# Depthwise convolution of the feed-forward layer as matmuls with diagonal weights

## The chip, the cores and the metric

The kernel runs on one core of one Trainium2 chip. The metric is the device time of one execution in microseconds (us). Three runs of the kernel before took 442.48 us in the median (442.3 to 443.04). The profile is of one more execution, which took 443.42 us; the recorded span in it is 441.6 us long, so 1.8 us lie around the span.

## The reference, cut to what matters

A small vision transformer: patches of 32 images become 37 tokens of 256 numbers each, then come a segment attention, a quantised feed-forward layer with a convolution along the tokens, a causal attention, and a mixture of eight experts. The change touches the feed-forward layer:

```python
def bit_linear(x, w):                       # both rounded: x to 8 bits a row, w to -1, 0, 1
    xq = x + jax.lax.stop_gradient(act_quant(x) - x)
    wq = w + jax.lax.stop_gradient(weight_quant(w) - w)
    return jnp.einsum('bsd,hd->bsh', xq, wq)
def depthwise_conv1d(x_bcl, w, b):          # 3 taps, one filter a channel, zero padding of 1
    y = jax.lax.conv_general_dilated(x_bcl, w, window_strides=(1,), padding=[(1, 1)],
        dimension_numbers=('NCH', 'OIH', 'NCH'), feature_group_count=x_bcl.shape[1])
    return y + b[None, :, None]
h = bit_linear(x, w1)                       # 256 -> 1024
h = depthwise_conv1d(h.transpose(0, 2, 1), conv_w, conv_b)
h = jax.nn.silu(h.transpose(0, 2, 1))
return bit_linear(h, w2)                    # 1024 -> 256
```

So each of the 1024 hidden channels is, along the tokens of an image, left tap times the token before, plus middle tap times the token itself, plus right tap times the token after, plus a bias, and then goes through SiLU.

## The kernel before, in words

The 32 images are worked in four groups (g = 0 to 3) of 8 images, T = 296 tokens each. The hidden channels lie on the 128 partitions, in HC = 8 parts (m = 0 to 7), so a part of one group is a tile of 128 x 296 numbers. All engines run programs of their own that are written out in one order: the table ORDER lists the steps with a lag each, and in each period each engine goes through the table once and does a step with lag n for group "period minus n". Steps named a_ belong to the first attention (lag 0 or 1), b_ to the feed-forward layer (1 or 2), c_ to the second attention and the routing (2 or 3), s_ are done once. An engine never overtakes in its own order; it waits on semaphores, one per kind of event (`need(engine, event, group, how many)`). Because of the lags, TensorE has matmuls of the three stages between each other: while group g is in the feed-forward layer, group g+1 is projected for the first attention and group g-1 is in the second.

The parts of the feed-forward layer that matter, with lines of the kernel before:

- TensorE, `hidden` (L659 to L669), called by b_f1a for parts 0 to 2, by b_f1b for 3 to 5 and by b_f1c for 6 and 7: two bf16 matmuls a part, into two PSUM banks by turns (psB bank 0 and 1).
- VectorE, `convolved` (L1145): multiplies the part by deqB and writes it into hpad (L1153), a ring of RING = 5 padded tiles; then adds the left tap (L1160) one part and the right tap (L1165) two parts later to yc. Both read two tiles of SBUF.
- ScalarE, `convolved` (L893): the middle tap with the bias, from hpad to yc (L899), and SiLU from yc to v (L905).
- VectorE, b_amax (L1181): the largest value of each token over all of v, once the eight SiLUs are done. The quantisation of v and the second matmul (L700) hang on it.
- Between these, TensorE does c_cols3 and a_cols (L551, transposes), c_yv (L713), c_v (L721), a_proj and a_proj2 (L598), c_sc (L731, L733) and a_prod (L608). VectorE waits for c_sc (L1226) and then makes the products of the first attention (L1056, L1057), and only then comes to L1181.
- GpSimd works out the reciprocal roots of the layer norms (L432, L434), adds a bias row (L442) and makes diagonal tiles out of ident (L451, L458). It begins with the tables of constants; blkno and eno, two of them, serve the plan of the experts at the end.

After the four groups the experts run over 26 blocks of 128 tokens (from about 330 us). Their scratch tiles bw lie on yc, and hTe lies on hpad.

## Time and profile before

| | |
|---|---|
| median of 3 runs | 442.48 us |
| profiled execution, and its span | 443.42 us, 441.6 us |
| TensorE matmul busy | 332.8 us, 75% |
| VectorE busy | 282.7 us, 64% |
| ScalarE busy | 124.0 us, 28% |
| GpSimd busy | 122.1 us, 28% |
| stretch of group 0's hidden parts | 68 to 95 us |
| of group 1, 2, 3 | 122 to 147, 181 to 206, 241 to 263 us |
| experts | from about 330 us to the end |

Times in the rows are microseconds from the span's start. The share of busy time is a mean over stages with different limits; a change to one stage is read from that stage. A matmul of fp32 operands leaves two records in the profile, one of bf16 operands one: c_yv has four matmuls a group, and L713 shows eight records. The records of matmuls overlap: each one's length holds the time in which the result drains, so what a run of matmuls takes from the engine is read from the start of the next one, or from the chain of waits, in which pieces do not overlap.

### The profile page before, as it was taken

To read this page: it belongs to the slowest core of one execution; us is meant where nothing else is said; L and a number is where in the kernel's file an instruction comes from. 1 tells how busy PE (TensorE), PEld (TensorE's weight loads), DVE (VectorE), ACT (ScalarE), POOL (GpSimd) and SP (SyncE) were. 2 spreads that over 40 slices of the span, in tenths; PEclk is the share of its full clock that TensorE was granted. 3 is DMA by queue.
4 is the path that set the end of the run, shared out by engine and by line. 5 is a ranking of instruction groups with operands and counts; after the bars stand their busy time and mean duration, and the time that the engine had idled before them with its cause. 6 is when DMAs were issued, how large, how long until landed. Compare 5 with 4: busy or idle time off the path is not lost.

```text
span 441.6 us, 6583 instructions
## 1 busy us (share of the span) xinstructions
PE 332.8 (75%) x1788; PEld 270.0 (61%) x1789; DVE 282.7 (64%) x892; ACT 124.0 (28%) x254; POOL 122.1 (28%) x146
## 2 busy tenths in 40 slices
PE   0989696846989569898583836574648999999993
PEld 0676574545768358677462525452417999999992
DVE  3069456887789788797886687603713556666662
ACT  1013004810168010492101750011003333333320
POOL 7020014010320201382105502261330243444444
PEclk9988587775999558996557875686586999999998
DMA  8899982000099000013910201020112344444433
GB/s 276 305 313 335 336 257 85 1 0 1 1 370 447 28 1 1 0 42 106 323 49 4 53 0 30 0 56 21 25 41 73 50 73 62 71 73 74 69 48 36
DMA packets 32468, 45.67 MB, mean 103 GB/s; under 512 B 5965, under 2 KB 29690, under 8 KB 31802
## 3 DMA queue, kind: packets, MB, share of 16 engines
q1 hardware_dynamic: 23238, 37.11, 25.4%
q0 software_dynamic: 7968, 5.92, 9.3%
q10 hardware_dynamic: 1236, 2.33, 1.6%
q8 instruction: 11, 0.18, 0.2%
q14 instruction: 15, 0.12, 0.1%
HBM read 22.17 MB, written 23.14 MB: 103 GB/s over the span
## 4 chain that ended last, share of the span: by engine, by line
PE 34%; DVE 29%; DMA 15%; issue 12%; POOLq 4%; POOL 3%; ACT 2%; ACTq 1%; SPq 0%; DVEq 0%
DMA out_rows<-front,yrow 10%; PE psA L562 5%; DVE vmax L1181 4%; DMA inb<-in_inb 3%; PE psA L598 3%; PE psB L700 3%; POOLq L494 3%; PE psA L638 3%; PE psB L713 2%; DVE lnst L1021 2%; PE psB L721 2%; PE psB L745 2%; DVE v L1191 2%; POOL dispatched L480 2%; PE psB L667 1%
## 5 line engine op out<-in xcount | busy, mean ns | idle before, releaser
L500 POOL DMA_INDIRECT out_rows<-front,yrow x26 | 40.3, 1550 | 72.4 <-DVE front L1378 35.9
L789 PEld LDWEIGHTS psB<-xT,v 128*128 128x128 f32 x416 | 52.3, 198 | 3.0 <-ACT xT L967 1.7
L789 PE MATMUL psB<-xT,v 128*128 128x128 f32 x416 | 52.9, 282 | 0.9 <-ACT xT L967 0.9
L798 PE MATMUL psA<-mw,hpad 128*128 x208 | 49.5, 381 | 0.8 <-DVE hpad L1367 0.8
L432 POOL TENSOR_SCALAR lnv<-lnmv 111x3 f32<-111x3 f32 x16 | 3.8, 235 | 149.3 <-DVE lnmv L1024 149.3
L562 PE MATMUL psA<-tokw,front 128*111 128x256 f32 (+1 forms) x144 | 33.2, 391 | 11.7 <-DMA mw<-in_posr 11.7
L798 PEld LDWEIGHTS psA<-mw,hpad 128*128 128x128 f32 x208 | 37.5, 190 | 5.5 <-issue 1.4
L480 POOL DMA_INDIRECT dispatched<-xs,slotu x24 | 33.8, 1407 | 15.5 <-DVE slotu L1296 8.8
L562 PEld LDWEIGHTS psA<-tokw,front 128*111 128x111 f32 (+1 forms) x144 | 24.8, 173 | 18.9 <-issue 11.4
L1367 DVE TENSOR_SCALAR hpad<-psB,mb 128x128 f32<-128x128 f32 x104 | 29.3, 344 | 6.1 <-PE psB L789 5.2
L963 ACT ACTIVATE v<-mw 128x1024 f32 x26 | 27.5, 1057 | 18.6 <-issue 18.6
L1352 DVE SCALAR_TENSOR_TENSOR gate<-front,bres 128x1 f32<-128x1 f32 x26 | 5.7, 219 | 40.8 <-issue 29.7
L598 PE MATMUL psA<-xT,fusw 128*128 128x320 f32 x96 | 30.0, 470 | 0.0
L967 ACT ACTIVATE xT<-psA 128x256 f32<-128x256 f32 x26 | 10.0, 383 | 58.8 <-PE psA L780 58.8
L598 PEld LDWEIGHTS psA<-xT,fusw 128*128 128x128 f32 x96 | 19.6, 209 | 8.1 <-issue 2.2
L458 POOL TENSOR_SCALAR diag<-ident,qsc 111x111 f32<-111x111 f32 x12 | 6.8, 575 | 61.5 <-DVE qsc L1123 61.5
L886 ACT ACTIVATE xq<-xnB,magic,qsc 111x256 f32<-111x256 f32 (+1 forms) x12 | 6.3, 590 | 58.7 <-DVE qsc L1123 58.7
L1153 DVE TENSOR_TENSOR hpad<-psB,deqB 128x296 f32<-128x296 f32 x32 | 14.4, 458 | 9.3 <-PE psB L667 9.0
L899 ACT ACTIVATE yc<-hpad,convb,convw 128x296 f32<-128x296 f32 x32 | 19.5, 627 | 2.7 <-DVE hpad L1153 2.4
L608 PEld LDWEIGHTS psA<-headsel,front 128*128 128x128 f32 x144 | 19.3, 217 | 1.2 <-DVE front L1057 0.7
L608 PE MATMUL psA<-headsel,front 128*128 128x4 f32 x144 | 19.0, 269 | 0.2 <-DVE front L1057 0.2
L1181 DVE TENSOR_REDUCE vmax<-v 128x296 f32<-128x2368 f32 x4 | 18.8, 4700 | 0.0
(239 smaller groups left out, 652.8 us busy)
## 6 DMA issues: line engine op xcount, KB each, us to landing
dispatched<-padrow SPq DMA_DIRECT2D x5, 2470.0 KB, 21.4
mw<-in_mw SPq DMA_DIRECT2D x2, 4096.0 KB, 18.3
front<-in_pat SPq DMA_DIRECT2D x4, 888.0 KB, 5.2
front<-dispatched SPq DMA_DIRECT2D x26, 130.0 KB, 2.3
out_rows<-padrow SPq DMA_DIRECT2D x1, 3328.0 KB
mw<-in_w1f SPq DMA_DIRECT2D x1, 1024.0 KB, 9.4
mw<-in_w2f SPq DMA_DIRECT2D x1, 1024.0 KB, 10.6
front<-in_mb SPq DMA_DIRECT2D x1, 1024.0 KB, 6.1
```

Of the source, the lines that this page charges most:

```text
L480: p.indirect_dma_start(out=disp, out_offset=bass.IndirectOffsetOnAxis(ap=slotu[g % 2][0:n, k, i:i + 1], axis=0), in_=xs2[g % 2][0:n, i, :] ...
L500: p.indirect_dma_start(out=out, out_offset=bass.IndirectOffsetOnAxis(ap=yrow[:, q:q + 1], axis=0), in_=yb[:, j, :], in_offset=None, comput ...
L562: ins = mm(row_slot(psA, i, 2), pat[:, c, COL[i]:COL[i] + ROWS[i]], tokw[:, c, :], start=(c == 0), stop=(c == FC - 1))
L598: ins = mm(psA[:, bank, 0:TP], fusw[:, c, o * 128:(o + 1) * 128], xT40[:, c, :], start=(c == 0), stop=(c == DC - 1))
L608: ins = mm(psA[:, 0, o:o + 4], prod[:, r, c, off:off + 128], headsel[:], start=True, stop=True)
L789: ins = mm(psB[:, j, f * 128:(f + 1) * 128], w1s[:, j, c, f * 128:(f + 1) * 128], xbT[:, j, c, :], start=(c == 0), stop=(c == DC - 1))
L798: ins = mm(psA[:, 2 + j, 0:D], hTe[:, j, f, :], mw2[:, bass.ds(e, 1), f, :], start=(f == 0), stop=(f == FFC - 1))
L899: inc(A(dst, hpad[:, m % RING, :, 1:S + 1], ACT.Identity, bias=convb[:, m:m + 1], scale=convw[:, m, 1:2]), "cact")
L963: inc(A(w1s[:, j], mw1[:, bass.ds(e, 1), :, :], ACT.Copy), "w1_in")
L1153: inc(d.tensor_tensor(hpad[:, m % RING, :, 1:S + 1], psB[:, (m + 1) % 2, 0:T].rearrange("p (n s) -> p n s", s=S), deqB[:].rearrange("p (n ...
L1181: inc(d.tensor_reduce(vmax[:], v[:].rearrange("p m t -> p t m"), AX, ALU.max, apply_absolute_value=True), "vmaxs")
L1367: inc(d.tensor_scalar(hTe[:, j, f, :], psB[:, j, f * 128:(f + 1) * 128], mb1[:, bass.ds(e, 1), f], 0.0, ALU.add, ALU.max), "hTs")
```

## The change

The three taps become three fp32 matmuls that add up in one PSUM bank. For every part and tap there is a diagonal weight tile of 128 x 128 (convd), made once by GpSimd in a new step s_taps: 24 products of ident with a column of convw. TensorE does the taps of part m-1 behind the first matmuls of part m, and there is a new call of `hidden`, b_f1d, for the last part. The first matmuls now have one PSUM bank (psB bank 1) and the convolution the other (bank 0). ScalarE's SiLU reads that bank and adds the bias; its middle-tap instruction goes, and VectorE's two tap instructions go. The ring hpad has 4 tiles. yc goes, and the scratch of the experts' plan moves onto convd; blkno and eno become small rows that are read repeatedly.

```diff
-RING = 5
+RING = 4
 ORDER = ... "c_v:2 b_f1c:1 a_proj:0 s_taps:0 b_f1d:1 c_sc:2 a_proj2:0 a_prod:0 b_amax:1 ..."
-        yc = sb("yc", [128, RING, T])
+        convd = sb("convd", [128, HC, 3, 128])
...
@@ GpSimd, after a_ln of group 0
+            def s_taps(g):
+                pool.wait_ge(w_ffn, N_FFN)
+                for m in range(HC):
+                    for k in range(3):
+                        ins = p.tensor_scalar(convd[:, m, k, :], ident[:], convw[:, m, k:k + 1], None, ALU.mult)
+                ins.then_inc(taps, 1)
...
@@ TensorE, hidden(g, lo, hi)
                 for m in range(lo, hi):
-                    if m == 1:
-                        need(pe, "deqBs", g)
-                    if m >= 2:
-                        need(pe, "deq", g, m - 1)
-                    for c in range(DC):
-                        ins = mm(psB[:, (m + 1) % 2, 0:T], w1q[:, c, m * 128:(m + 1) * 128], xqT[:, c, :],
-                                 start=(c == 0), stop=(c == DC - 1))
-                    inc(ins, "f1_mm")
+                    if m >= 1:
+                        need(pe, "deq", g, m)
+                    if m < HC:
+                        for c in range(DC):
+                            ins = mm(psB[:, 1, 0:T], w1q[:, c, m * 128:(m + 1) * 128], xqT[:, c, :],
+                                     start=(c == 0), stop=(c == DC - 1))
+                        inc(ins, "f1_mm")
+                    if m >= 1:
+                        j = m - 1
+                        if j == 0:
+                            need(pe, "deqBs", g)
+                            pe.wait_ge(taps, 1)
+                        else:
+                            need(pe, "silu", g, j)
+                        for k in range(3):
+                            ins = mm(psB[:, 0, 0:T], convd[:, j, k, :], hpad[:, j % RING, :, k:k + S],
+                                     start=(k == 0), stop=(k == 2))
+                        inc(ins, "conv")
+            def b_f1d(g):
+                hidden(g, HC, HC + 1)
...
@@ ScalarE, convolved(g, lo, hi)
-                        inc(A(dst, hpad[:, m % RING, :, 1:S + 1], ACT.Identity, bias=convb[:, m:m + 1],
-                              scale=convw[:, m, 1:2]), "cact")
-                        inc(A(v[:, m - 3, :], yc[:, (m - 3) % RING, :], ACT.Silu), "silu")
+                    if m >= 1:
+                        j = m - 1
+                        need(act, "conv", g, j + 1)
+                        inc(A(v[:, j, :], psB[:, 0, 0:T], ACT.Silu, bias=convb[:, j:j + 1]), "silu")
...
@@ VectorE, convolved(g, lo, hi)
-                        inc(d.scalar_tensor_tensor(y, hpad[:, j % RING, :, 0:S], convw[:, j, 0:1], y, ALU.mult, ALU.add), "cv1")
-                        inc(d.scalar_tensor_tensor(y, hpad[:, j % RING, :, 2:S + 2], convw[:, j, 2:3], y, ALU.mult, ALU.add), "cv2")
```

TensorE's order in the third period, from the transposes of c_cols3 (a row is a line of the kernel, the operation, output and inputs, partitions x columns, and how many stand in a row). Before:

```order
L551 MATMUL psB<-ident,xs 128x111 x4
L551 MATMUL psB<-ident,xs 128x74 x2
L667 MATMUL psB<-xqT,w1q 128x296 x6
L713 MATMUL psB<-xT,aqk 128x296 x4
L551 MATMUL psA<-ident,xnA 128x111 x4
L551 MATMUL psA<-ident,xnA 128x74 x2
L667 MATMUL psB<-xqT,w1q 128x296 x6
L721 MATMUL psB<-avT,xT 111x256 x4
L721 MATMUL psB<-avT,xT 74x256 x2
L667 MATMUL psB<-xqT,w1q 128x296 x4
L598 MATMUL psA<-xT,fusw 128x320 x8
L731 MATMUL psB<-xT,yT 111x111 x2
```

In the changed kernel, whose lines are numbered anew (L675 is the first matmul, L686 the convolution, L735 c_yv, L560 a_cols), from the first matmuls on:

```order
L675 MATMUL psB<-xqT,w1q 128x296 x4
L686 MATMUL psB<-hpad,convd 128x296 x3
L675 MATMUL psB<-xqT,w1q 128x296 x2
L686 MATMUL psB<-hpad,convd 128x296 x3
L735 MATMUL psB<-xT,aqk 128x296 x4
L560 MATMUL psA<-ident,xnA 128x111 x4
L560 MATMUL psA<-ident,xnA 128x74 x2
L675 MATMUL psB<-xqT,w1q 128x296 x2
L686 MATMUL psB<-hpad,convd 128x296 x3
L675 MATMUL psB<-xqT,w1q 128x296 x2
L686 MATMUL psB<-hpad,convd 128x296 x3
```

and the end of the same stretch, up to c_sc (L753; L607 is a_proj):

```order
L675 MATMUL psB<-xqT,w1q 128x296 x2
L686 MATMUL psB<-hpad,convd 128x296 x3
L607 MATMUL psA<-xT,fusw 128x320 x8
L686 MATMUL psB<-hpad,convd 128x296 x3
L753 MATMUL psB<-xT,yT 111x111 x2
```

Seven convolutions of a group thus stand ahead of a_proj and all eight ahead of c_sc; nothing else has moved.

GpSimd's order after the tables, before:

```order
L432 TENSOR_SCALAR lnv<-lnmv 111x3
L434 TENSOR_TENSOR lnr<-lnv,power 111x3
L442 TENSOR_TENSOR hA<-hA,ob 111x768
L432 TENSOR_SCALAR lnv<-lnmv 111x3
L434 TENSOR_TENSOR lnr<-lnv,power 111x3
L451 TENSOR_SCALAR diag<-ident,deqs 111x111 x3
```

and after:

```order
L433 TENSOR_SCALAR lnv<-lnmv 111x3
L435 TENSOR_TENSOR lnr<-lnv,power 111x3
L443 TENSOR_TENSOR hA<-hA,ob 111x768
L450 TENSOR_SCALAR convd<-ident,convw 128x128 x24
L433 TENSOR_SCALAR lnv<-lnmv 111x3
L435 TENSOR_TENSOR lnr<-lnv,power 111x3
L460 TENSOR_SCALAR diag<-ident,deqs 111x111 x3
```

The 24 products stand between the bias row of group 0 and the second layer norm of group 0.

## Rows read from the trace of the kernel before

**Rows 1.** Page, part 1: busy us, share of the span, instructions.
```profile
PE 332.8 (75%) x1788; PEld 270.0 (61%) x1789; DVE 282.7 (64%) x892; ACT 124.0 (28%) x254; POOL 122.1 (28%) x146
```

**Rows 2.** Windows of groups 0 to 3: window, length, busy per engine, granted clock last.
```profile
68.00:95.00 27.00, 20.44 (x102) 14.10 (x100) 21.52 (x44) 14.87 (x31) 3.70 (x5) 0.78 0.11 35
122.00:147.00 25.00, 21.32 (x133) 17.26 (x134) 22.57 (x47) 16.62 (x39) 2.92 (x3) 0.95 0.90 373
181.00:206.00 25.00, 22.21 (x133) 18.16 (x134) 22.53 (x47) 16.61 (x39) 12.01 (x9) 0.93 0.14 29
241.00:263.00 22.00, 13.37 (x69) 10.10 (x70) 15.71 (x29) 13.80 (x29) 7.62 (x6) 0.81 0.13 29
```

**Rows 3.** Chain of waits, group 1: start, length, what.
```profile
124.96 0.48 DVE hpad L1153
...
125.91 1.99 PE psB L713 x8
127.90 0.51 PE psA L551 x6
...
129.65 2.59 PE psB L721 x12
...
132.75 4.31 PE psA L598 x16
...
142.05 4.63 DVE vmax L1181
```

**Rows 4.** Timeline, group 1: start, length, instruction, in brackets the idle before.
```profile
125.48 0.42 PE L667 MATMUL psB<-xqT,w1q 128*128 128x296 bf16 x2 [0.69 <-DVE hpad L1153]
125.74 2.16 PE L713 MATMUL psB<-xT,aqk 128*128 128x296 f32 x8
...
136.89 0.55 PE L731 MATMUL psB<-xT,yT 128*111 128x111 f32 x4
...
138.66 0.39 DVE L1226 TENSOR_REDUCE mx<-psB 111x2 f32<-111x222 f32 x1 [1.02 <-PE psB L733]
```

**Rows 5.** Groups by line of what goes: busy, mean ns, idle before.
```profile
L1160 DVE SCALAR_TENSOR_TENSOR yc<-hpad,convw,yc 128x296 f32<-128x296 f32 x32 | 17.3, 541 | 0.0
L1165 DVE SCALAR_TENSOR_TENSOR yc<-hpad,convw,yc 128x296 f32<-128x296 f32 x32 | 16.1, 513 | 0.0
L899 ACT ACTIVATE yc<-hpad,convb,convw 128x296 f32<-128x296 f32 x32 | 19.5, 627 | 2.7 <-DVE hpad L1153 2.4
L905 ACT ACTIVATE v<-yc 128x296 f32<-128x296 f32 x32 | 13.6, 442 | 0.9 <-DVE yc L1165 0.9
```

**Rows 6.** Chain of waits, group 0.
```profile
72.92 0.69 PE psB L667 x2
...
80.50 5.58 PE psA L598 x16
...
86.11 0.54 ACT kT L867
...
86.67 0.66 DVE front L1056
```

**Rows 7.** Chain of waits, group 3.
```profile
244.78 0.68 PE psB L667 x2
245.46 2.70 PE psB L713 x8
...
256.53 0.52 DVE yc L1165
257.05 0.30 DVE mx L1226
```

**Rows 8.** Timeline, setup: VectorE and TensorE.
```profile
29.34 2.27 DVE L998 TENSOR_REDUCE wsum<-mw 128x1 f32<-128x2048 f32 x1
31.54 2.27 DVE L999 TENSOR_REDUCE wsum<-mw 128x1 f32<-128x2048 f32 x1
...
34.81 2.48 DVE L1008 TENSOR_SCALAR mw<-mw,wscale 128x2048 f32<-128x2048 f32 x2
...
41.76 0.65 DVE L1056 TENSOR_TENSOR front<-qT,kT 128x480 f32<-128x480 f32 x1
...
42.81 5.54 PE L608 MATMUL psA<-headsel,front 128*128 128x4 f32 x36 [0.23 <-DVE front L1057]
```

**Rows 9.** Timeline, GpSimd: setup, and group 1's bias row.
```profile
29.58 1.81 POOL L442 TENSOR_TENSOR hA<-hA,ob 111x768 f32<-111x768 f32 x1 [1.25 <-DVE xnA L1030]
62.96 0.23 POOL L432 TENSOR_SCALAR lnv<-lnmv 111x3 f32<-111x3 f32 x1 [31.57 <-DVE lnmv L1024]
...
127.89 1.81 POOL L442 TENSOR_TENSOR hA<-hA,ob 111x768 f32<-111x768 f32 x1 [1.65 <-DVE xnA L1030]
```

**Rows 10.** Timeline, VectorE beside that bias row.
```profile
129.09 0.94 DVE L1160 SCALAR_TENSOR_TENSOR yc<-hpad,convw,yc 128x296 f32<-128x296 f32 x1
```

**Rows 11.** Groups by line: GpSimd's diagonal tiles.
```profile
L458 POOL TENSOR_SCALAR diag<-ident,qsc 111x111 f32<-111x111 f32 x12 | 6.8, 575 | 61.5 <-DVE qsc L1123 61.5
```

**Rows 12.** Line L713, weight loads: duration ns min/median/max, first and last start.
```profile
L713 PEld LDWEIGHTS psB<-xT,aqk x32: 190/190/337, 125.6 to 291.2; 128*128 128x128 f32 x32
```

**Rows 13.** Timeline, TensorE behind group 1's L1181.
```profile
156.25 1.50 PE L645 MATMUL psB<-diag,onesf 111*128 111x111 f32 x6
157.54 1.19 PE L551 MATMUL psB<-ident,xs 111*128 111x111 f32 x6
159.49 2.17 PE L756 MATMUL psB<-wr,xT 128*111 128x8 f32 x12 [0.75 <-ACT xT L948]
...
165.46 4.16 PE L700 MATMUL psB<-w2q,vq 128*111 128x256 bf16 x24
```

More of the change, by code:

```diff
@@ L58 @@
          "a_tok:0 a_tok2:0 s_bias:0 b_ln2:1 c_st3:2 b_norm2:1 c_ln3:2 s_fuse:0 b_q:1 "
-         "a_ln:0 c_slot:3 c_slot2:3 c_cols3:2 b_f1a:1 a_norm:0 c_yv:2 a_cols:0 s_tern:0 b_f1b:1 c_v:2 b_f1c:1 a_proj:0 "
+         "a_ln:0 c_slot:3 c_slot2:3 c_cols3:2 b_f1a:1 a_norm:0 c_yv:2 a_cols:0 s_tern:0 b_f1b:1 c_v:2 b_f1c:1 a_proj:0 s_taps:0 "
          "b_f1d:1 c_sc:2 a_proj2:0 a_prod:0 b_amax:1 c_pv:2 a_soft:0 c_ln4:2 ").split()
@@ L210, in vit_tower @@
         own = sb("own", [128, NBLK])
[L211 to L212 removed]
         bturn = sb("bturn", [1, 2, NBLK], I32)
[L214 to L217 removed]
+        blkno = sb("blkno", [128, NBLK])
+        eno = sb("eno", [128, E])
+        bw = convd[:].rearrange("p m k c -> p (m k c)")[:, 0:5 * NBLK * E].rearrange("p (j b e) -> p j b e", b=NBLK, e=E)
+        rest = convd[:].rearrange("p m k c -> p (m k c)")[:, 5 * NBLK * E:]
+        bres = rest[:, 0:4 * NBLK].rearrange("p (n b) -> p n b", b=NBLK)
+        yoff = rest[:, 4 * NBLK:5 * NBLK]
+        turn = rest[0:1, 5 * NBLK:7 * NBLK].rearrange("p (n b) -> p n b", b=NBLK)
         gate2 = sb("gate2", [128, XBUF, 2])
@@ L255, in vit_tower @@
         w_tok, w_attn, w_ffn, w_l1, w_late, w_moe = (sem(n) for n in ("w_tok", "w_attn", "w_ffn", "w_l1", "w_late", "w_moe"))
-        constants, tables = sem("constants"), sem("tables")
+        constants, tables, taps = sem("constants"), sem("tables"), sem("taps")
         clipped, counting = sem("clipped"), sem("counting")
@@ L1298, in _ @@
             in_order(s_bias, s_tern, a_ln, a_norm, a_prod, a_soft, a_pv, a_pv2, a_out, b_ln2, b_norm2, b_q, b_f1a, b_f1b, b_f1c,
-                     b_f1d, b_amax, b_spread, b_round, b_f2, b_f2b, c_st3, c_ln3, c_sc, c_pv, c_ln4, c_rt, c_rank)
+                     b_amax, b_spread, b_round, b_f2, b_f2b, c_st3, c_ln3, c_sc, c_pv, c_ln4, c_rt, c_rank)
             steps = [0]
@@ L1310, in _ @@
             shift = used
+            blocks = blkno[:].unsqueeze(2).to_broadcast([128, NBLK, E])
             need(dve, "rt", G - 1)
```

49 lines of the change are left out of this document (13 added, 36 removed).

## The prediction

> **What bounds the kernel now.** First the page's part 1 [rows 1]: TensorE is busy 75% and VectorE 64%, ScalarE and GpSimd 28% each. By these shares the change takes work from the second engine and gives it to the first, but shares are means over stages. So next the windows of the four stretches that are changed [rows 2]. In those of groups 1 and 2, TensorE is busy 21.3 and 22.2 us of 25, at a granted clock of 0.95 and 0.93, and VectorE 22.6 and 22.5: both are nearly full. For group 0 it is 20.4 and 21.5 of 27, for group 3 13.4 and 15.7 of 22. Which of two full engines sets the end is told by the chain of waits. In group 1 [rows 3] it runs through c_yv, the transposes, c_v and a_proj on TensorE, and VectorE's idle time before L1226 is 1.02 us spent on TensorE [rows 4]: VectorE had finished its taps and waited for c_sc. TensorE from 125.48 to 136.89 stops only for two short waits, one of which is the 0.69 in [rows 4]. So in groups 1 and 2 VectorE's taps lie beside matmuls that end later. In group 0 the chain goes over a_proj to ScalarE's kT copy, to VectorE's products at 86.67 [rows 6]; in group 3, which has no a_ work left, it lies on VectorE's taps [rows 7]. After that comes L1181 in every group, and then a serial string that the change doesn't touch.
>
> **What goes.** 64 tap instructions of VectorE, 33.4 us busy, and 32 of ScalarE, 19.5 us [rows 5]. In groups 0 to 2 I cost this at nothing: what hides it is TensorE. In group 3 the saving is real, but I show below that TensorE overtakes it.
>
> **What a convolution costs on TensorE.** c_yv is four fp32 matmuls of the same shape, 128x128 by 296 columns, and takes 1.99 us of the chain [rows 3], 0.498 each. Three are 1.49 us, 24 are 11.9 us a group, 47.8 in all. That is at the full clock; at the lower level twice as much.
>
> **What the two single banks cost.** The convolution of a part can't start until SiLU has read the one before out of bank 0. Two first matmuls take 0.26 of the engine (125.48 to 125.74) but their record is 0.42 long [rows 4], so a result comes 0.16 after the engine is free. VectorE's hpad ends at 125.44 [rows 3] and TensorE starts at 125.48: a hop between engines is 0.04. SiLU takes 0.44 [rows 5]. The turn is 0.16 + 0.04 + 0.44 + 0.04 = 0.68 us, and the next part's first matmuls fill 0.26 of it: 0.42 idle. It arises where two convolutions have nothing else between them. By the order in TensorE's program that is 5 times in group 0, 4 times in groups 1 and 2, and in group 3 4 times and once in full (0.68). SiLU from PSUM with a bias is not in the trace; its bounds are 0.3 and the 0.63 of L899 [rows 5], I take L905's 0.44 as the nearest. The far end would add 18 x 0.19 = 3.4 us.
>
> **Groups 1 and 2.** The engine's position where old and new part is 125.48, after hpad's first part. Now follow 7 first matmuls (7 x 0.26 = 1.82), 7 convolutions (10.43), c_yv 1.99, transposes 0.51, c_v 2.59, 4 waits (1.68), a_proj 4.31 [rows 3], and the eighth convolution 1.49: 24.8 us, so c_sc starts at 150.3 instead of 136.89 [rows 4]. That is 13.4 us later, VectorE's products and L1181 stand behind c_sc, and both groups pay: 26.8.
>
> **Group 0.** No c_ work, so less to do. From 72.92 [rows 6]: 1.82 + 10.43 + 0.51 + 5 x 0.42 = 14.9 us. But a pair of first matmuls takes 0.69 here against 0.42, so the clock is at its lower level of 1.2 GHz. I take it to be so for the first convolution and the first matmuls on both sides of it, 0.26 + 1.49 + 0.26 extra less the 0.26 that then fill the wait: 1.75. a_proj starts at 89.5, takes 4.31, and kT's copy is done 0.16 + 0.04 + 0.54 later at 94.6. The products began at 86.67: 7.9 us. If the clock comes back at once it is 6.2.
>
> **Group 3.** From 244.78 [rows 7]: 1.82 + 11.92 + 1.99 + 2.59 + 1.68 + 0.68 = 20.7. c_yv took 2.70 here against 1.99, so 1.42 of it, to 246.9, was at the lower level; 2.1 us of it cost 1.05. c_sc starts at 266.5 and VectorE gets it 1.77 later (136.89 to 138.66 in [rows 4]), at 268.2. Before, L1226 came at 257.05, behind the last tap. 11.2 us, although VectorE's taps are gone.
>
> **The diagonal tiles.** 24 products of GpSimd. One of 111 columns took 0.575 [rows 11], with 128 at most 0.66: 14 to 16 us, from 31.4, when the bias row ends, and GpSimd's next job is at 62.96 [rows 9]. TensorE wants the tiles at 72.9. So nobody waits for them. But they are in VectorE's way. Beside group 1's bias row, which GpSimd works at from 127.89 to 129.70 [rows 9], a tap of VectorE took 0.94 instead of 0.51 and ended 0.33 after 129.70 [rows 10]: it stood until GpSimd was through. A reduction was not slowed (2.27 beside the bias row and without it, [rows 8]). From 34.81 VectorE rounds the feed-forward weights in six instructions (two of them 2.48 us, [rows 8]) and then makes products out of two SBUF tiles; the first pair gates TensorE's a_prod at 42.81. That chain waits for nothing else. If each of 8 instructions stands for most of one GpSimd product, 0.5 us, it is 4.0 us; bounds are nothing and 8 x 0.66 = 5.3. I take 4.0, as [rows 10] shows a whole block and not a share. What GpSimd loses in turn takes it to about 55 us; its cover is 8 us.
>
> The Trainium skill ("SBUF — State Buffer", section "SBUF: two separate sides") says that the port pair the two engines share is a lock for a whole instruction, taken by VectorE when it reads two SBUF tensors or runs in a two-port mode. By this rule the six weight instructions wait too and 4.0 stands; by [rows 10] alone, an instruction with two SBUF inputs, only the last two of the eight would surely wait, and it is 1.0.
>
> The shorter memset of hpad, the smaller tables and the plan's broadcast reads lie off the chain or are instructions of the same size: nothing, within 0.3 us either way.
>
> **Sum.** 7.9 + 13.4 + 13.4 + 11.2 + 4.0 = 49.9 us. The profiled execution took 443.42, so it becomes 493.3; it stood 0.94 above the median, which gives **492.4 us**. What is late next is again L1181: VectorE idles before it, on c_sc.
>
> **Rivals.**
> - *VectorE was the bound, and its relief counts (faster).* For it: it is as full as TensorE in [rows 2]. If all 64 taps fell out of the path: 33.4 less, 409 us. It decides only where TensorE has room for 12 us a group beside VectorE; in groups 1 and 2 it has 3 to 4 of 25. Group 3 alone has room, and even there TensorE ends later. 2%.
> - *The clock falls in the waits.* If TensorE runs the convolutions at 1.2 GHz throughout groups 1 and 2, that is 2 x 11.9 more: 516 us. For it: the opening gap grows, since the second first matmul now waits for hpad. Against: the longest idle spell inside is 1.1 us, and after 0.69 of idle the rows read full rate [rows 4]. 6%.
> - *The denser matmuls give clock back later.* Behind L1181 TensorE runs at the lower level: L700's 24 matmuls take 4.16 [rows 13], though 256 columns at the rate of c_yv's one pass (0.498 / 4 x 256 / 296) would be 0.108 each, 2.6. With L645, L551 and L756 up to 4 us a group could be had in three groups: 480 us. Against: L1181 makes TensorE idle as before. 8%.
> - *Weights don't load under the matmuls.* 48 loads of 0.19 [rows 12] a group would add 9.1 us, 36 in all: 529 us. Against: c_yv has new weights for each of its four matmuls and 0.498 each holds them. 1%. The Trainium skill ("TensorE: Matmul & The Clock Gate", "The mechanism") says that weights load beside running matmuls only when the row group differs, which would be this case; [rows 3] speak against it.
> - *The tiles come late.* Should GpSimd need over 1.7 us for each, TensorE waits for them at 72.9, at 2.0 each for 7 us: 499. 2%.
>
> **Chances and range.** The sum's own mechanism 80%, with its bounds (0 to 5.3 for GpSimd, SiLU up to 3.4 more, the clock at the openings 2 to 3 either way) 484 to 501. The rivals above 19%, no net change 1%. What this kernel's measurement can tell from no change is 0.2%. I give 479 to 504, which takes in the returned clock and the late tiles. Faster by over 0.2%: 2%, within: 1%, slower: 97%.
>
> **What would show it.** In the profile after: 192 records of the convolution line; TensorE idle about 0.42 four times in it in groups 1 and 2; c_sc's first matmul 24.8 us after the first hpad; VectorE's idle before L1226's counterpart at some 10 us a group instead of 1; a_prod of the setup starting near 46.8 and some VectorE instructions 0.5 us longer there; the stretch behind L1181 unchanged. I am wrong if TensorE has long idle spells in the stretches, if a convolution is far from 1.49 us, or if the setup ends when it did.

## The result, and the profile after

The changed kernel takes 495.28 us in the median (492.07 to 497.34, four runs), against 442.76 (442.3 to 444.84, four runs) for the kernel before, run beside it: a ratio of 1.116, with an interval of 1.111 to 1.120. The forecast was 492.4, in a range of 479 to 504. The profiled execution took 497.34 us with a span of 495.5, which is 53.9 us more than the 441.6 of before.

First the page of the changed kernel: parts 1 and 2, the head of part 4, and two groups of part 5 (the columns are those of [rows 1] and [rows 5]).

```profile
PE 383.8 (77%) x1980; PEld 304.6 (61%) x1981; DVE 256.7 (52%) x828; ACT 112.2 (23%) x222; POOL 142.5 (29%) x170
...
PEclk9999697966999756999857589565759799999998
...
PE 46%; DVE 24%; DMA 9%; issue 9%; ACT 4%; DVEq 3%; POOL 3%; POOLq 2%; ACTq 0%; SPq 0%
...
L686 PE MATMUL psB<-hpad,convd 128*128 128x296 f32 x192 | 58.9, 445 | 6.1 <-ACT v L922 5.9
...
L922 ACT ACTIVATE v<-psB,convb 128x296 f32<-128x296 f32 x32 | 16.2, 508 | 51.9 <-PE psB L686 51.9
```

VectorE's share fell from 64% to 52% and TensorE's hardly moved, 75% to 77%, because the span grew with it: TensorE is 51.0 us busier and the kernel 53.9 us longer. The convolutions (L686) are 58.9 us of records, and TensorE waits 6.1 us before them, nearly all of it on SiLU (L922). That idle time is counted from the ends of records, which overlap the wait; counted from start to start a turn idles 0.51 us, as worked out below, and there are 18 of them.

The windows of the groups' stretches, which are longer now (they answer to [rows 2]):

```profile
74.00:101.00 27.00, 25.51 (x103) 17.31 (x101) 8.34 (x17) 8.60 (x19) 2.02 (x2) 0.90 0.00 1
132.00:168.00 36.00, 32.79 (x175) 24.70 (x173) 12.66 (x31) 14.09 (x31) 2.92 (x3) 1.00 0.63 260
198.00:234.00 36.00, 32.79 (x156) 23.78 (x155) 13.92 (x45) 11.52 (x24) 15.48 (x16) 1.00 0.08 18
280.00:313.00 33.00, 26.08 (x114) 18.23 (x114) 8.19 (x12) 10.31 (x21) 7.19 (x6) 0.86 0.09 20
```

Before, TensorE and VectorE were both nearly full. Now TensorE is busy 32.8 of 36 us in groups 1 and 2, and VectorE 12.7 and 13.9. The granted clock is 1.00 there, 0.95 and 0.93 before. So the prediction's second rival (the clock falls in the waits, 516 us) did not come about.

The chain of waits in group 1 (it answers to [rows 3]):

```profile
135.96 1.51 PE psB L686 x6
137.47 0.02 issue
137.50 0.52 ACT v L922
138.01 0.04 issue
138.06 1.76 PE psB L686 x6
139.82 1.99 PE psB L735 x8
...
153.73 1.76 PE psB L686 x6
155.49 4.31 PE psA L607 x16
```

And the timeline of TensorE, with the first instruction that VectorE has behind it (they answer to [rows 4]):

```profile
135.54 0.43 PE L675 MATMUL psB<-xqT,w1q 128*128 128x296 bf16 x2 [0.87 <-DVE hpad L1169]
135.80 1.66 PE L686 MATMUL psB<-hpad,convd 128*128 128x296 f32 x6
137.29 0.41 PE L675 MATMUL psB<-xqT,w1q 128*128 128x296 bf16 x2
138.06 1.76 PE L686 MATMUL psB<-hpad,convd 128*128 128x296 f32 x6 [0.35 <-ACT v L922]
139.66 2.16 PE L735 MATMUL psB<-xT,aqk 128*128 128x296 f32 x8
...
161.13 0.55 PE L753 MATMUL psB<-xT,yT 128*111 128x111 f32 x4
...
162.89 0.39 DVE L1229 TENSOR_REDUCE mx<-psB 111x2 f32<-111x222 f32 x1 [9.01 <-PE psB L755]
```

From 135.54 to c_sc at 161.13 it is 25.59 us; the forecast said 24.8. VectorE idles 9.01 us before L1229, where it had idled 1.02.

A table of the groups tells where the 53.9 us lie. A group is counted from the start of its first hpad instruction to the start of the reduction of the largest value (L1181 before, L1184 now); "between" is from there to the next group's first hpad.

| | before | after | more | forecast |
|---|---|---|---|---|
| up to group 0 | 72.41 | 72.85 | 0.44 | 4.0 |
| group 0 | 16.93 | 26.70 | 9.77 | 7.9 |
| between 0 and 1 | 35.62 | 35.46 | -0.16 | 0 |
| group 1 | 17.01 | 31.19 | 14.18 | 13.4 |
| between 1 and 2 | 41.94 | 42.86 | 0.92 | 0 |
| group 2 | 17.00 | 31.19 | 14.19 | 13.4 |
| between 2 and 3 | 43.35 | 42.56 | -0.79 | 0 |
| group 3 | 13.34 | 26.34 | 13.00 | 11.2 |
| from there to the end | 184.0 | 186.35 | 2.35 | 0 |

### The profile page after: what moved, and what is told of

Same layout as the page of the kernel before. It is cut to its first block, busy times and chain, and to the rows that moved or that the text cites. A ratio compares the mean times of both kernels' runs of the same rounds, so it can differ in the third digit from the quotient of the medians.

```text
span 495.5 us, 6872 instructions
## 1 busy us (share of the span) xinstructions
PE 383.8 (77%) x1980; PEld 304.6 (61%) x1981; DVE 256.7 (52%) x828; ACT 112.2 (23%) x222; POOL 142.5 (29%) x170
## 4 chain that ended last, share of the span: by engine, by line
PE 46%; DVE 24%; DMA 9%; issue 9%; ACT 4%; DVEq 3%; POOL 3%; POOLq 2%; ACTq 0%; SPq 0%
PE psB L686 11%; PE psA L571 7%; DMA out_rows<-front,yrow 6%; PE psB L722 3%; PE psA L607 3%; DVE vmax L1184 3%; PE psB L743 3%; DVEq L1365 2%; PE psA L647 2%; PE psB L735 2%; DMA mw<-in_posr 2%; DVE lnst L1038 2%; ACT v L922 2%; PE psA L617 2%; PE psB L767 2%
## 5 line engine op out<-in xcount | busy, mean ns | idle before, releaser
L686 PE MATMUL psB<-hpad,convd 128*128 128x296 f32 x192 | 58.9, 445 | 6.1 <-ACT v L922 5.9
L686 PEld LDWEIGHTS psB<-hpad,convd 128*128 128x128 f32 x192 | 36.4, 201 | 22.1 <-ACT v L922 11.2
L571 PE MATMUL psA<-tokw,front 128*111 128x256 f32 (+1 forms) x144 | 34.8, 404 | 11.8 <-DMA mw<-in_posr 11.8
L489 POOL DMA_INDIRECT dispatched<-xs,slotu x24 | 33.1, 1380 | 15.5 <-DVE slotu L1299 8.8
L607 PE MATMUL psA<-xT,fusw 128*128 128x320 f32 x96 | 28.6, 452 | 0.0
L922 ACT ACTIVATE v<-psB,convb 128x296 f32<-128x296 f32 x32 | 16.2, 508 | 51.9 <-PE psB L686 51.9
L1356 DVE SCALAR_TENSOR_TENSOR gate<-front,convd 128x1 f32<-128x1 f32 x26 | 5.7, 220 | 41.0 <-issue 30.3
L607 PEld LDWEIGHTS psA<-xT,fusw 128*128 128x128 f32 x96 | 18.9, 200 | 7.6 <-issue 1.0
L450 POOL TENSOR_SCALAR convd<-ident,convw 128x128 f32<-128x128 f32 x24 | 21.6, 921 | 0.0
L1229 DVE TENSOR_REDUCE mx<-psB 111x2 f32<-111x222 f32 x4 | 1.6, 390 | 37.9 <-PE psB L755 37.9
```

What stands on the lines that cost most here:

```text
L450: ins = p.tensor_scalar(convd[:, m, k, :], ident[:], convw[:, m, k:k + 1], None, ALU.mult)
L489: p.indirect_dma_start(out=disp, out_offset=bass.IndirectOffsetOnAxis(ap=slotu[g % 2][0:n, k, i:i + 1], axis=0), in_=xs2[g % 2][0:n, i, :] ...
L571: ins = mm(row_slot(psA, i, 2), pat[:, c, COL[i]:COL[i] + ROWS[i]], tokw[:, c, :], start=(c == 0), stop=(c == FC - 1))
L607: ins = mm(psA[:, bank, 0:TP], fusw[:, c, o * 128:(o + 1) * 128], xT40[:, c, :], start=(c == 0), stop=(c == DC - 1))
L686: ins = mm(psB[:, 0, 0:T], convd[:, j, k, :], hpad[:, j % RING, :, k:k + S], start=(k == 0), stop=(k == 2))
L922: inc(A(v[:, j, :], psB[:, 0, 0:T], ACT.Silu, bias=convb[:, j:j + 1]), "silu")
```

## Experiments

All ratios are to the kernel before in the same batch of runs. "Groups" are the four stretches of the table, read in each kernel's own trace.

### Were VectorE's taps on the path?

The kernel before, without the two tap instructions (the waits for them and the lines that only serve them go too, and are cut here):

```diff
...
-                        inc(d.scalar_tensor_tensor(y, hpad[:, j % RING, :, 0:S], convw[:, j, 0:1], y, ALU.mult, ALU.add), "cv1")
...
-                        inc(d.scalar_tensor_tensor(y, hpad[:, j % RING, :, 2:S + 2], convw[:, j, 2:3], y, ALU.mult, ALU.add), "cv2")
...
-                        need(act, "cv2", g, m - 2)
+                        need(act, "cact", g, m - 2)
```

> The kernel before, with VectorE's two tap instructions left out (the left and right tap are not computed; SiLU follows the middle tap). It takes the relief for VectorE alone, at no price for TensorE. My theory (in groups 0 to 2 the taps lie beside matmuls that end later): only group 3, where the chain lies on the taps, gains some 2.4 us, and group 0 about 1.3, as the first matmuls wait less for hpad: 438 to 440 us. Rival (VectorE's relief counts): 64 taps of 0.435 us each fall out of the path, 28 us, about 415 us.

It took 439.46 us (438.97 to 440.95), ratio 0.993 (0.990 to 0.995). The groups are 14.31, 17.01, 17.01 and 13.05: group 0 is 2.62 us shorter (I had expected 1.3), groups 1 and 2 not at all, and group 3 only 0.29, where I had expected 2.4. VectorE's first instruction behind c_sc in group 1 of this run:

```profile
136.13 0.39 DVE L1215 TENSOR_REDUCE mx<-psB 111x2 f32<-111x222 f32 x1 [5.29 <-PE psB L733]
```

It idles 5.29 us there instead of 1.02: the time set free goes into a longer wait for TensorE. 33.4 busy us of VectorE were worth some 3. The chain of [rows 7] names VectorE in group 3, and yet its relief gives only 0.29 us there. This run's own chain tells why:

```profile
242.30 3.41 PE psB L713 x8
...
252.76 1.37 ACT v L905 x4
```

c_yv ran at the lower clock for longer (3.41 us for 2.70), and behind it the chain lies on ScalarE: its middle taps, its function table, V's copies and the last four SiLUs end at 254.13, where the reduction of the largest value starts at 254.15. With VectorE's taps gone, ScalarE's string is the next to end.

### What a matmul of a convolution costs

One matmul for a part instead of three:

```diff
-                        for k in range(3):
+                        for k in (1,):
```

> The changed kernel with the middle tap alone, one fp32 matmul a part instead of three (the left and right tap are not computed); the weights, the banks and all waits stay. My theory (TensorE is in line from the first hpad to c_sc): 64 matmuls of 0.498 us go, 31.9 us, and with them what the lower clock adds to them in groups 0 and 3 (1 to 3 us): 460 to 463 us, still about 19 us above the kernel before. Rival (the turn through the single bank is what costs, the matmuls lie beside it): under 10 us less, above 485. Rival (weight loads don't hide): 64 x 0.88, 56 us less, 439.

It took 463.89 us (462.72 to 465.32), ratio 1.046. The groups are 19.60, 23.28, 23.28 and 18.37, which is 7.91 us less than in the changed kernel in groups 1 and 2, 7.97 in group 3, and 7.10 in group 0, where more of the work ran at the lower clock than in the changed kernel. For 16 matmuls of 0.498 us it would be 7.97. So in groups 1 to 3 every one of them lies on the path. The median ended 0.9 us above my interval.

The operands in bf16 (hpad and the diagonal tiles):

```diff
-                            ins = mm(psB[:, 0, 0:T], convd[:, j, k, :], hpad[:, j % RING, :, k:k + S],
+                            ins = mm(psB[:, 0, 0:T], convdb[:, j, k, :], hpadb[:, j % RING, :, k:k + S],
```

> The changed kernel with hpad and the diagonal weights rounded to bf16, so that each tap is one bf16 pass; the convolution is less exact, nothing is left out. My theory: a convolution falls from 1.49 to 0.37 us, 32 x 1.12 = 36 us less, and the opening clock loss shrinks: 457 to 460 us. What then remains over the kernel before is the turn through SiLU (about 18 x 0.6) and 32 x 0.37 of matmuls, less group 3's taps. Rival (moving the matmuls' data or the waits is the bound): above 470.

It took 461.36 us (460.69 to 462.2), ratio 1.042, 1.4 us above my interval. Groups: 17.33, 22.28, 22.29 and 17.54; groups 1 and 2 lose 8.9 us, as 8 x 1.12 = 9.0 says. What is left over the 17.0 of before, 5.3 us, is three bf16 matmuls (reckoned at 0.37; the rows below have 0.40 from start to start behind a wait) eight times, 3.0, and the turns through SiLU. The rows of TensorE show them in the same place of this kernel:

```profile
132.59 0.56 PE L688 MATMUL psB<-hpad,convd 128*128 128x296 bf16 x3 [0.18 <-ACT v L924]
132.99 0.41 PE L677 MATMUL psB<-xqT,w1q 128*128 128x296 bf16 x2
133.75 0.56 PE L688 MATMUL psB<-hpad,convd 128*128 128x296 bf16 x3 [0.35 <-ACT v L924]
```

### Is SiLU in the turn?

A second activation of ScalarE ahead of each SiLU, 216 columns of the same bank (0.415 us in its record):

```diff
+                        A(psB[:, 0, T:512], psB[:, 0, 0:512 - T], ACT.Silu, bias=convb[:, j:j + 1])
                         inc(A(v[:, j, :], psB[:, 0, 0:T], ACT.Silu, bias=convb[:, j:j + 1]), "silu")
```

> The changed kernel with one more SiLU instruction ahead of each, over 216 columns of the same bank, into unused columns of it. It lengthens the turn from convolution to convolution by about 0.35 us and nothing else. My theory (TensorE stands in that turn 18 times, and nothing covers it): 18 x 0.35 = 6.3 us more, and a little where a short step stood between: 500 to 504 us. Rival (the turns are covered): no change, 495.

It took 500.55 us (498.97 to 501.77), ratio 1.129. The groups are 27.62, 32.51, 32.51 and 28.25: 1.32 us more in groups 1 and 2, which is 0.33 for each of the four turns, and 1.91 in group 3. With 0.92 in group 0 it is together 5.5 us. The turns are real: only where two convolutions follow each other with nothing else between them does ScalarE's time reach TensorE.

### Do GpSimd's products cost the setup 4 us?

The 24 products are left out and the tiles set to a constant by one memset at the start:

```diff
+            p.memset(convd[:], 0.01)
...
-                for m in range(HC):
-                    for k in range(3):
-                        ins = p.tensor_scalar(convd[:, m, k, :], ident[:], convw[:, m, k:k + 1], None, ALU.mult)
+                ins = p.memset(convd[:, 0, 0, 0:1], 0.01)
```

> The changed kernel with GpSimd's 24 products left out; the weight tiles are filled with a constant by one early memset instead (so the convolution mixes channels and is not the reference's). All matmuls and waits stay. In the changed kernel GpSimd took 21.6 us for the 24, with one of 3.6 us, while VectorE's six weight instructions from 35.99 to 43.57 took 7.58 us against 6.95 before. My theory now: VectorE, working back to back, keeps the SBUF ports and GpSimd pays; without the products those six go back to 6.95 and the products to their length, some 0.6 to 1.0 us off the setup: 494 to 495 us. Rival (my first reckoning, 0.5 us for each of eight instructions, hidden now by something else): 4 us less, 491, and VectorE's chain 4 us shorter.

It took 493.52 us (490.53 to 497.25), ratio 1.114, within the spread of the changed kernel. The products' worth is therefore read from the traces alone. VectorE's chain in the setup of the changed kernel (it answers to [rows 8]), with TensorE's a_prod (L617) behind it, and GpSimd's products by their line:

```profile
35.99 2.86 DVE L1025 TENSOR_SCALAR mw<-mw,wscale 128x2048 f32<-128x2048 f32 x2
...
43.57 0.64 DVE L1073 TENSOR_TENSOR front<-qT,kT 128x480 f32<-128x480 f32 x1
...
44.71 4.34 PE L617 MATMUL psA<-headsel,front 128*128 128x4 f32 x36 [1.18 <-DVE front L1074]
...
L450 POOL TENSOR_SCALAR convd<-ident,convw x24: 601/608/3597, 32.4 to 53.3; 128x128 f32<-128x128 f32 x24
```

and without the products:

```profile
34.98 2.48 DVE L1024 TENSOR_SCALAR mw<-mw,wscale 128x2048 f32<-128x2048 f32 x2
...
41.92 0.65 DVE L1072 TENSOR_TENSOR front<-qT,kT 128x480 f32<-128x480 f32 x1
```

VectorE's six weight instructions take 7.58 us beside the products (35.99 to 43.57), 6.94 without them and 6.95 in the kernel before. So the products cost VectorE 0.6 us here and not 4. The six other traces that have the products show 0.6 three times and 0.3 three times. It was GpSimd that stood: its median product takes 0.608 us, but one took 3.60 and the mean of the 24 is 0.92. From 36.44 to 44.60, while VectorE worked through most of its six instructions and the first two behind them, GpSimd got through three products. That reads as two engines that exclude each other, with VectorE, which had one instruction right behind the other, getting nearly all the turns. The Trainium skill ("SBUF — State Buffer", section "SBUF: two separate sides") says that whichever of the two starts first holds the shared ports for its whole instruction; the trace agrees that GpSimd stood for the length of several VectorE instructions, but a lock handed over at every instruction's end would have cost VectorE a product each time, and it didn't.

### Two banks, to take SiLU out of the turn

In bf16, with the eight pairs of first matmuls first and then the convolutions by turns in two banks, so that SiLU of one part runs beside the next convolution. The ring hpad now holds all eight parts. `taps3` does three matmuls a part into psB bank (j + 1) % 2; its definition and the changes of the other engines are cut here:

```diff
             def b_f1a(g):
-                hidden(g, 0, 3)
+                hidden(g, 0, 4)
             def b_f1b(g):
-                hidden(g, 3, 6)
+                hidden(g, 4, 8)
             def b_f1c(g):
-                hidden(g, 6, HC)
+                taps3(g, 0, 4)
             def b_f1d(g):
-                hidden(g, HC, HC + 1)
+                taps3(g, 4, 8)
```

> The bf16 taps again, but all eight first matmuls of a group come first, by turns into two banks, and then the eight convolutions by turns into the same two banks, with hpad as a ring of eight bf16 tiles, so that a convolution waits for the SiLU before last. Theory: what the bf16 taps still cost over the kernel before (about 5.3 us in groups 1 and 2 each) is 3.0 us of matmuls and 2.3 us of turns through one bank; here only the 3.0 and short waits remain, some 3 us in groups 1 and 2, 0 to 2 in groups 0 and 3: 449 to 454 us. Rival (the order, not the bank, costs, or the SiLU pace of ScalarE takes the bank's place): 458 to 462.

A miss: 460.07 us (457.78 to 461.19), ratio 1.036. Groups 16.50, 23.05, 22.95 and 17.56, no better than with one bank. ScalarE and TensorE in group 1:

```profile
135.51 0.37 ACT L946 ACTIVATE V<-psB 74x256 f32<-74x256 f32 x1
135.90 1.28 ACT L926 ACT_TABLE_LOAD   x1
137.19 0.91 ACT L926 ACTIVATE v<-psB,convb 128x296 f32<-128x296 f32 x2
```

All convolutions now come behind c_v, so ScalarE does c_v's copies first and only then, in line, loads the table for SiLU: 1.28 us in which TensorE waits with both banks full (2.00 us of idle before its third convolution). In the changed kernel the same load stood at 135.13, behind xT's copy, in time that ScalarE had to spare. The Trainium skill ("ScalarE: Activation LUTs", section "What ACT_TABLE_LOAD costs") gives 1283 ns for the load, which the trace agrees with, and about 1380 more for a drain; here SiLU starts 1.29 us after the load's start, and no drain shows.

To see whether that was the cause, the first two convolutions were put ahead of c_v (the diff is to the version just above):

```diff
             def b_f1b(g):
                 hidden(g, 4, 8)
+                taps3(g, 0, 2)
             def b_f1c(g):
-                taps3(g, 0, 4)
+                taps3(g, 2, 6)
             def b_f1d(g):
-                taps3(g, 4, 8)
+                taps3(g, 6, 8)
```

> The bf16 version with two banks, in another order: the first two convolutions of a group come right behind the eight pairs of first matmuls and ahead of c_v, four more behind c_v, the last two behind a_proj. In the version before it ScalarE did the copies of V first and then had its 1.28 us table load in line ahead of the first SiLU, and TensorE waited 2.00 us for it. My reading says that here this load falls into the time in which ScalarE has nothing to do, since it comes with c_yv still running, and that groups 1 and 2 take about 21.0 us from the first hpad to the largest value instead of 23.0, group 3 about 16: 452 to 457 us in all. The rival: the wait is VectorE's and ScalarE's own pace (hpad 0.47 a part, SiLU 0.51 with the hops) and not the table load; then the wait only moves and the kernel stays at 459 to 461.

It took 457.99 us (454.16 to 458.64), ratio 1.032 (1.028 to 1.037). Groups 17.66, 21.64, 21.55 and 15.39.

```profile
131.56 1.28 ACT L927 ACT_TABLE_LOAD   x1
133.05 0.90 ACT L927 ACTIVATE v<-psB,convb 128x296 f32<-128x296 f32 x2 [0.21 <-PE psB L692]
136.03 0.60 ACT L949 ACTIVATE V<-psB 111x512 f32<-111x512 f32 x1 [2.07 <-PE psB L750]
```

The load is hidden (it ends 0.21 us before SiLU's input is there), and groups 1 and 2 gain 1.4 us, not the 2.0 that I expected: ScalarE has V's copies in front of the third SiLU now, and TensorE waits 0.57 us for that. Group 0 is 1.16 us longer: six convolutions instead of four stand ahead of its a_proj, which begins 9.93 us after the first hpad instead of 8.76. The table load was a cause, with a smaller price than I gave it (the order of the convolutions changed with it, so the 1.4 us are of both); the median ended 1 us outside of my interval.

### The clock in the openings

Six matmuls of no use (128 columns, fp32) in the opening wait of groups 0 and 3:

```diff
+                    if m == 1 and g in (0, G - 1):
+                        need(pe, "h1", G - 1 if g else 0)
+                        for n in range(6):
+                            mm(psA[:, 0, 0:128], onesf[:], ident[:], start=True, stop=True)
                     if m >= 1:
                         need(pe, "deq", g, m)
```

> The changed kernel with six fp32 matmuls of 128 columns into an unused bank, put into TensorE's wait for the first hpad in groups 0 and 3; they compute nothing that is used. In these two groups the first convolution ran at the lower clock (2.96 us against 1.49) after 1.35 and 0.56 us of idle. Theory: the rate in the opening is given by what TensorE did before, so with the gap filled the clock stays up or comes back earlier: 1 to 3 us less in group 0, 0 to 1.5 in group 3, 491 to 494 us. Rival (the filling only costs its own time, 6 x 0.22 to 0.44 us where it isn't hidden): 495 to 497, and the first convolution stays at 2.96.

It took 493.98 us (490.8 to 495.31), ratio 1.113. The opening of group 0 in the changed kernel:

```profile
73.35 0.67 PE L675 MATMUL psB<-xqT,w1q 128*128 128x296 bf16 x2 [1.35 <-DVE hpad L1169]
73.82 3.17 PE L686 MATMUL psB<-hpad,convd 128*128 128x296 f32 x6
76.78 0.70 PE L675 MATMUL psB<-xqT,w1q 128*128 128x296 bf16 x2
77.58 2.60 PE L686 MATMUL psB<-hpad,convd 128*128 128x296 f32 x6
```

and with the six matmuls (L674) ahead:

```profile
72.89 1.50 PE L674 MATMUL psA<-ident,onesf 128*128 128x128 f32 x12
74.41 0.43 PE L679 MATMUL psB<-xqT,w1q 128*128 128x296 bf16 x2
74.67 1.66 PE L690 MATMUL psB<-hpad,convd 128*128 128x296 f32 x6
```

Behind 1.35 us of idle, the first convolution runs at the lower level of 1.2 GHz (2.96 us to the next instruction) and the second is still slow (2.44). With work in the wait both run at 2.4 GHz (1.50, 1.60), and group 0 takes 24.16 us instead of 26.70. Not all of these 2.5 us are the filler's: in the profile without GpSimd's products, which has no filler, the second convolution of group 0 ran at 2.4 GHz too (77.14 to 78.74, 1.60) and the group took 25.67. So about 1 us of it differs from one execution to another, and the medians, 493.98 and 495.28 with ranges that overlap, do not tell the two kernels apart. In group 3 the convolutions are at full rate as well, but there the six matmuls themselves ran at the lower rate for 2.6 us and held the opening up: 26.27 against 26.34, nothing gained.

### Could denser work give clock back behind the groups?

This was the third rival of the prediction, at 480 us. In the changed kernel, behind group 1, L700's counterpart and the matmuls ahead of it run at the lower level still, so the rival didn't come about:

```profile
180.16 0.54 PE L623 MATMUL psA<-identb,prs 128*72 128x128 bf16 x3 [4.27 <-DVE prs L1098]
180.48 1.51 PE L654 MATMUL psB<-diag,onesf 111*128 111x111 f32 x6
...
189.70 5.33 PE L722 MATMUL psB<-w2q,vq 128*111 128x256 bf16 x24
```

What would such clock be worth? That is tested in the kernel before, by putting work into the waits. Four kernels, all with this helper (the first two without the choice of `ps`); the banks are ones that hold nothing at that moment:

```diff
+            def fill(bank, count, ps=psA):
+                for n in range(count):
+                    mm(ps[:, bank, 0:128], onesf[:], ident[:], start=True, stop=True)
```

The first fills the openings of groups 0 and 3 (four each) and the wait ahead of group 3's c_cols3 (eight).

> The kernel before, with matmuls of no use (128 fp32 columns each, into a bank that nobody reads) in three places in which TensorE waits and matmuls at the lower clock follow: four each in the openings of groups 0 and 3, and eight in the wait ahead of the third transposes of group 3, behind which c_yv takes 3.7 us instead of 1.99 and c_v 2.8 to 5. If TensorE's rate there hangs on what it did just before, c_yv falls to about 2.0 and the kernel gains 1.5 to 3 us: 439.5 to 441.5 against 442.8, a version faster than both. The rival: the rate at these places isn't to be had by filling, or the fillers run over the end of the wait and cost what they give: 442 to 444.

442.92 us (441.55 to 444.32), ratio 1.000 (0.998 to 1.002): nothing, as the rival of my expectation had it. c_yv of the c_ work behind group 3 did go from 3.72 to 2.26 us (start to the end of its records), but group 3's opening lost 0.77, as in the experiment before.

The second fills the softmax waits of all groups (twelve each, in a_soft) besides the eight.

> The kernel before, with twelve matmuls of no use in each group's wait for the softmax (4.27 us idle in group 1) besides the eight ahead of group 3's third transposes. Behind that wait stand the matmuls that the prediction's third rival spoke of: L645, L551, L756 and L700, of which L700 takes 4.16 to 4.37 us where the full rate would be 2.6. If the denser work gives the clock back there and these matmuls are on the path, up to 4 us a group in three groups: 431 to 438. If the clock falls again in the waits between them (0.75, 2.5, 3.7 us), or if the fillers run past the softmax, it is 441 to 446.

442.63 us (440.21 to 443.8), ratio 0.997 (0.995 to 0.999), a weak gain, less than I had put as the good case. The third leaves group 0 out and has eleven instead of eight:

```diff
             def a_soft(g):
+                if g:
+                    need(pe, "proj_sb", g)
+                    fill(3, 12)
                 need(pe, "smx", g)
```

> The kernel before with the twelve idle-time matmuls in the softmax waits of groups 1, 2 and 3 only, and eleven instead of eight ahead of group 3's third transposes. In the run with all four waits filled, the twelve of group 0 ran at the lower clock, took 5.3 us in a shorter wait and cost some 1.9 us, while the stretches from the largest value to the next group's first hpad became 0.8 and 1.6 us shorter. So without group 0 the kernel should take 439.5 to 441.5 against 442.8, about 0.4 to 0.7% less. Those few tenths come from L645, L551 and L756 at the full rate (0.8 us up to the quantisation); the rest of the 1.9 us that they save goes into TensorE's wait for VectorE's cntb. The rival: the gain of 1.2 us in the run before was chance, and this one is within 0.2% of the kernel before.

440.12 us (438.13 to 442.71), ratio 0.993 (0.991 to 0.996): as expected, and the 1.2 us of the run before were no chance. Its TensorE in the stretch of [rows 13]:

```profile
151.46 4.65 PE L548 MATMUL psA<-ident,onesf 128*128 128x128 f32 x24
...
156.12 0.84 PE L652 MATMUL psB<-diag,onesf 111*128 111x111 f32 x6
156.80 0.68 PE L555 MATMUL psB<-ident,xs 111*128 111x111 f32 x6
158.23 1.21 PE L765 MATMUL psB<-wr,xT 128*111 128x8 f32 x12 [0.75 <-ACT xT L957]
...
163.24 0.21 PE L773 MATMUL psB<-cntb,before 111*128 111x32 bf16 x1 [3.23 <-DVE cntb L1283]
...
164.68 4.85 PE L707 MATMUL psB<-w2q,vq 128*111 128x256 bf16 x24
```

L652, L555 and L765 take 2.73 us of records instead of 4.86 [rows 13]. Then TensorE waits 3.23 us for VectorE (1.29 in the kernel before), which takes nearly 2 us of it back, and L707 behind that wait is slow again. The last fills that wait as well:

```diff
             def c_rank(g):
+                if g < G - 1:
+                    fill(0, 11, psB)
                 need(pe, "rt", g, 6)
```

> As the run beside it, with eleven more such matmuls ahead of the ranks (L764) in TensorE's wait for cntb, which is 3.2 us once the work before it runs at full rate. Behind it stand L629 and L700's 24 matmuls, 4.2 to 4.5 us at the lower rate. If these run at the full rate (2.6), TensorE is done with them some 1.6 us earlier, but L638 then waits for VectorE's oTc, which in the kernel before ended only 0.13 us behind L700; so I expect at most 0.5 us a group more: 438.5 to 441. The rival: the string is TensorE's, and each group gives the 1.6 us: 435 to 437.

439.25 us (438.54 to 440.07), ratio 0.991 (0.988 to 0.993).

```profile
164.44 2.79 PE L707 MATMUL psB<-w2q,vq 128*111 128x256 bf16 x24
168.98 2.84 PE L645 MATMUL psA<-owT,oTc 128*111 128x256 f32 x12 [1.76 <-DVE oTc L1118]
```

L707 takes 2.79 us for 4.85, two us less, and L645 then waits 1.76 us for VectorE's oTc: the gain is gone in the next line. In its profiled execution the next group begins at 183.10 instead of 183.40, so 0.3 us stayed. Over the run before, 0.9 us of median, at intervals that overlap, is not a sure difference. Against the kernel before, the intervals of both lie below 1, at 0.7 and 0.9% less: versions that beat both kernels, if by little.

## Why the prediction was right, and where it was not

**The bound.** Right. TensorE's program decides in groups 1 and 2, and VectorE's relief is hidden: groups 1 and 2 don't move at all when the taps go, and groups 1 to 3 lose what 16 matmuls take (7.91 to 7.97 us) when those are removed; group 0 loses 7.10. The first rival (409 us) is refuted by the first experiment.

**The price of a convolution.** 1.49 us forecast; 135.80 to 137.29 is 1.49. Right. The fourth rival, weights that don't load under the matmuls, would add 9.1 us a group. With 48 weight loads in it, group 1 has grown by 14.18 in all, of which the convolutions at 1.49 are 11.9, so there is no room for it. The Trainium skill ("TensorE: Matmul & The Clock Gate", section "The mechanism") has a sentence by which loads overlap only when the row group differs; against it stand three matmuls with three weight tiles in 1.49 us, and the measurement decides. The same section also lets a load be pulled ahead of running matmuls when it goes to the background weight buffer, and nothing in the trace speaks against that.

**The turn.** The mechanism was right and the price too low. Forecast 0.68 from the end of one convolution to the next, of which 0.42 idle. Measured 137.29 to 138.06, 0.77, of which 0.51 idle: SiLU from PSUM with the bias takes 0.508 in the mean and not the 0.44 that I took from L905. And a convolution that starts out of a wait takes 1.60 (138.06 to 139.66) where one in line takes 1.49. Four turns at 0.09 and four at 0.11 make 0.80 us a group: c_sc came after 25.59 us instead of 24.8, and the groups grew by 14.18 instead of 13.4.

**Group 0 and group 3.** 9.77 for 7.9, and 13.00 for 11.2. Of each, 0.09 and 0.11 in five turns is 1.0. The rest is the clock: I let the lower rate last through the first convolution in group 0 and 2.1 us in group 3. It lasted through a convolution and a half in group 0 (2.44 for the second) and through the whole first in group 3. The experiment on the openings gives 2.5 us for it in group 0, where I had 1.75; as said there, some 1 us of that differs between executions, so the miss is in part one of the execution profiled.

**The setup.** This is the step that failed: the term for the diagonal tiles was 4.0 us, and where VectorE works beside the products it measured 0.63 (7.58 for 6.95; 0.3 in three other executions). I had named a_prod near 46.8; it began at 44.71, 1.90 us later than before [rows 8]. Of these 1.90 us, 0.97 were there before the first product (xnA at 29.34 for 28.37) and 0.2 more came from the two matmuls ahead of the weights' mean (L544, 0.57 for 0.37). Group 0 then started only 0.44 later, since TensorE did a_prod in 4.34 us for 5.54: that 0.44 is a net of gains and losses and not the price of the products. By the prediction's own sign of being wrong, "if the setup ends when it did", it was wrong here.

I read from one tap that was held 0.43 us [rows 10] that each of eight instructions would stand for most of a product. What I left out of that reading: the bias row had begun at 127.89 [rows 9], in 0.90 us of idle time of VectorE (the hpad instruction behind it starts at 128.70), so VectorE's tap came upon an instruction that was under way. Whether that is what made it stand is not shown: the first weight instruction also began 0.13 us into a product, and it took 1.55 us for 1.29 with the product at 0.60, but in three other executions (bf16, doubled SiLU, mixed order) it was the product that stood (1.59) and VectorE took 1.30. What every execution shows is that in a row of VectorE instructions without a gap, GpSimd is the one that stands from the second on. The measured price is near the lower bound of my range (nothing).

**The tiles.** The last product started at 53.3, some 20 us before TensorE wanted the tiles, so the rival of the late tiles (499 us) did not come about.

**Between the groups.** Forecast at nothing: the three stretches sum to -0.03 us. The tail is 2.35 us longer, and the experts in it take the same time (109.3 against 109.2). The difference lies in the c_ work behind group 3, where c_yv and c_v take 4.33 and 5.05 us of the chain instead of 3.74 and 2.86. In the profiles of the experiments with one matmul, with bf16 and with the doubled SiLU, the tail was between 184.35 and 185.3. I take the rest for the clock's level at that place in one execution; that is not shown, as there are no traces of the timed runs.

**The sum.** 53.9 us measured in the profile, 49.9 forecast (the medians: 495.28, forecast 492.4). The terms missed by 3.7 in groups 0 and 3 (turn and clock) and 1.6 in groups 1 and 2 (turn), both too low, by 3.6 too high in the setup, and by 2.35 too low in the tail. That the total is closer than the parts deserve is luck, since the setup's miss and the others have opposite signs.

**The third rival.** It gave 480 us if denser work brought the clock back. It did not come, as the row of L722 above shows. The last four experiments say in addition that I had mis-sized it: what stands there is a string between TensorE and VectorE. In the last of them the clock gave nothing behind group 0, 0.8 us behind group 1 and 1.6 behind group 2, not 4 each. The waits take the rest.

## What to carry to other kernels

Before work is moved from one full engine to another, read which of the two waits for the other at the point where they meet. Where the engine to be relieved is the one that waits (VectorE, 1.02 us), its relief gives nothing, and the whole of what the other takes on is paid. A depthwise filter as diagonal matmuls uses one in 128 of the array's products and costs as much as a full one, in fp32 four times what it is in bf16 (1.49 and 0.37 us for three); two taps of 0.5 us on VectorE and one of 0.6 on ScalarE, hidden beside matmuls, are the cheaper way here even against the bf16 version. And where a result must leave a PSUM bank before the next may enter, count the turn (here 0.77 us, of which 0.51 idle) once for every place in which nothing else stands between.

## What the runs showed of the hardware that I had not expected

- VectorE's weight instructions and GpSimd's products behave as if they excluded each other, but not by turns: VectorE lost 0.64 us over six instructions (0.3 in three other executions), GpSimd about 7 us over 24 (21.57 us for what the median of 0.608 makes 14.6), one product standing 3.6.
- A convolution that begins out of a wait takes 0.11 us longer (1.60 for 1.49).
- The load of ScalarE's function table (1.28 us) is executed where its place in line is: it is free behind a copy with idle time after it, and cost 1.4 us a group when copies of a late matmul stood ahead of it.
- Matmuls of no use in an idle spell bring the ones behind it to the full rate (L645's counterpart 1.50 to 0.84, L700's 4.85 to 2.79), but filling a wait can start at the lower rate and then run over its end: 2.6 us in group 3's opening, and 5.3 us in the softmax wait of group 0.
